# A fused token, attention and expert kernel: tiles mapped over partitions, logits in a score bank, five orders moved

## The chip, the cores and the metric

The kernel runs on one core of a Trainium2 chip. TensorE (PE) multiplies and transposes, VectorE (DVE) and ScalarE (ACT) work on tiles and copy PSUM to SBUF, GpSimd (POOL) takes roots and issues gathers and scatters, SyncE (SP) issues nearly all other DMAs. The metric is the device time of one execution in microseconds (us). Three runs of the kernel before gave 3248.1 to 3254.92, median 3250.62.

## What is computed

64 images of 3x96x96 and 64 texts of 128 tokens of width 256. Patches are normalised, projected and normalised again; with a class token and the text that is 165 tokens an image. Then latent attention, an attention whose queries come from two of eight experts, and a feed-forward layer with two of sixteen experts a token:

```python
x = layernorm(x, ln1_g, ln1_b)
x = jnp.einsum('bhwp,pd->bhwd', x, W) + bias
x = layernorm(x, ln2_g, ln2_b)
...
scores = jnp.einsum('bhqd,bhkd->bhqk', qh, k_rec) / math.sqrt(d)
scores = scores * decay[None, None, :, :]
...
scores = jnp.einsum('bqeh,bkh->beqk', q, k)
scores = scores + jnp.take_along_axis(rel_s, rel_idx[None, None], axis=-1)
out = jnp.einsum('bqeh,ehd,bqe->bqd', ctx, o_w, gates)
return out + jnp.einsum('bqe,ed->bqd', gates, o_b)
...
gates = _topk_gates(x @ gate_w, KF)
h = jax.nn.relu(jnp.einsum('bsd,edh->bseh', x, w1) + b1)
```

## The kernel before

Everything is fp32. Each engine runs its own program, written out by hand; the order of the code is the order of the engine, and semaphores tie the engines together. Images go in pairs (330 tokens), 32 of them. There are five stages, one after the other.

**Patches** (to about 180 us). Four steps of 16 images; a step has six columns of patches (`w`). For a column DVE normalises (`normalize`, L1085), PE transposes it (L1633), ACT scales the six blocks (L823), PE multiplies by the weights (L1623, `embed`), DVE adds the bias out of bank_c or bank_p (L1115) and takes statistics of it (L1119) and of the next step's images (L1068). PE's order is: transposes of column w+1, matmuls of column w. In the first step DVE begins with an addition to the position table `peb` (L1060), behind a wait for all of ACT's loads of constants.

**Latent attention** (to about 1440 us), `latent_pair`: a pair has four quads `t` of four heads. PE makes the scores of a quad in four banks `wide` (L1707); DVE multiplies two of them by the decay (`latent_scores`, L1235) and takes the negated maximum (`latent_max`, L1241), twice a quad; ACT takes exponentials (L872). PE turns the weights of the quad before in six blocks through bank_p and bank_h by turns (`quad_turn`, L1729 and L1726); ACT copies blocks 0 and 2 out (L863), DVE blocks 1, 3, 4 and 5 (`latent_turned`, L1252). Block 5 goes into bank_h once block 3 is copied out. PE then multiplies by the values, and at a pair's end projects (`out_project`, L1763), which DVE adds (L1271, L1273). The next pair's projections are laid between.

**Mixture** (to about 2785 us), `mixture_step`: step k works on pair k (`now`), prepares pairs k+1 (`ahead`) and k+2, and finishes k-1 (`late`). On PE, in a row: scores (L1907), logits of the query gate (L1914), queries of all experts (L1867), turns of the normalised tokens (L1930), logits of the feed-forward gate in bank_h (L1941), three turns of the probabilities in bank_g, bank_h and bank_g (`turn_prob`, L1876, L1876, L1878), keys (L1957), gates turned (L1963), values applied (L1970, L1971), values of the next pair (L1979, L1984), the turn of the first gathered queries (`turn_queries`, L1889 in bank_h), the bias products (L1860 with `ob`), the second turn (L1889 in bank_g), relative scores (L1896), and the outputs (L1860 with `ow`) in two halves. Expert queries go to DRAM (SP, L611) and come back by six gathers of POOL (L770), whose landing L1889 waits for. DVE's copy of the logits out of bank_h is L1398.

**Tiles.** DVE works out (`tile_map`) for each of 180 tiles of 128 routed rows its expert and first row, on one partition with a tile per element: sixteen rounds of compare, add, add (L1566 to L1570). PE meanwhile folds a norm's bias into the first layer (L2048), 32 matmuls of one column. For each tile SP loads rows (L655, L656), PE turns them (L2028) and does both layers (L2036, L2043), POOL scatters (L791). XS semaphores `x_got` limit how far the loads run ahead of the turns.

**Combination** (from about 3066 us). For each pair DVE adds two expert rows to the residual (L1603, L1607); SP loads five pairs ahead (L663, L668) and stores (L681), with a wait for the store before:

```python
                if n:
                    sp.wait_ge(finished, 16 * n)
```

## Time and profile before

| | us |
|---|---|
| median of three runs | 3250.62 |
| profiled execution, its own time | 3249.57 |
| its span | 3247.8 |
| PE busy / DVE busy / ACT busy / POOL busy | 2729.8 / 2344.1 / 1638.2 / 763.7 |
| mean granted PE clock, share of full speed | 0.935 |

Busy time is summed over the span. A timeline row gives start, duration, engine, line, operation and count, and in brackets how long the engine had been idle and what ended that. Matmuls in fp32 leave two records each, a transpose one. The ends of matmuls are modelled, so starts are the better guide. A window row gives the stretch and its length, then busy us and (in brackets) instructions of PE, PE's weight loads, DVE, ACT and POOL, then the granted clock, the mean busy share of the 16 DMA engines, and GB/s.

### The profile page before, as it was taken

To read this page: it belongs to the slowest core of one execution; us is meant where nothing else is said; L and a number is where in the kernel's file an instruction comes from. 1 tells how busy PE (TensorE), PEld (TensorE's weight loads), DVE (VectorE), ACT (ScalarE), POOL (GpSimd) and SP (SyncE) were. 2 spreads that over 40 slices of the span, in tenths; PEclk is the share of its full clock that TensorE was granted. 3 is DMA by queue.
4 is the path that set the end of the run, shared out by engine and by line. 5 is a ranking of instruction groups with operands and counts; after the bars stand their busy time and mean duration, and the time that the engine had idled before them with its cause. 6 is when DMAs were issued, how large, how long until landed. Compare 5 with 4: busy or idle time off the path is not lost.

```text
span 3247.8 us, 62261 instructions
## 1 busy us (share of the span) xinstructions
PE 2729.8 (84%) x21021; PEld 1902.8 (59%) x21021; DVE 2344.1 (72%) x5883; ACT 1638.2 (50%) x5659; POOL 763.7 (24%) x871
## 2 busy tenths in 40 slices
PE   3759999999999999859999999999999998799600
PEld 2435666666666666536666666666666666677500
DVE  3538888888888888826777777777777776666544
ACT  2328778777877778713444444444444442355300
POOL 0000000000000000012333333333333332376500
PEclk9869999999999999979999999999999998799855
DMA  7110110001100110034454444444444443466676
GB/s 200 44 33 14 29 37 27 27 26 35 31 27 27 29 37 27 18 115 128 144 153 138 145 141 148 145 146 147 145 147 145 140 148 110 121 201 186 195 246 221
DMA packets 240581, 342.77 MB, mean 106 GB/s; under 512 B 34439, under 2 KB 207346, under 8 KB 235914
## 3 DMA queue, kind: packets, MB, share of 16 engines
q1 hardware_dynamic: 210058, 278.98, 28.8%
q0 software_dynamic: 27072, 57.96, 5.7%
q8 instruction: 171, 2.80, 0.4%
q10 hardware_dynamic: 3136, 1.84, 0.3%
q14 instruction: 144, 1.18, 0.1%
HBM read 182.61 MB, written 160.25 MB: 106 GB/s over the span
## 4 chain that ended last, share of the span: by engine, by line
PE 31%; DVE 9%; DMA 8%; issue 4%; POOL 1%; ACT 1%; SPq 0%; POOLq 0%; DVEq 0%
PE wide L1860 7%; PE bank_p L1867 3%; DMA out<-arena 3%; PE bank_c L1867 3%; PE wide L1907 2%; DMA expert_queries<-arena 2%; PE bank_p L2036 2%; PE bank_c L2036 2%; PE wide L1896 2%; DVE arena L1333 2%; DVE arena L1434 1%; DMA arena<-token_rows 1%; DMA arena<-expert_queries,qidx 1%; DVE arena L1432 1%; DVE arena L1431 1%
## 5 line engine op out<-in xcount | busy, mean ns | idle before, releaser
L872 ACT ACTIVATE arena<-arena 128x165 f32<-128x165 f32 x1536 | 646.1, 425 | 125.0 <-DVE arena L1241 125.0
L1235 DVE TENSOR_TENSOR arena<-wide,decay 128x990 f32<-128x990 f32 x256 | 302.9, 1183 | 102.8 <-PE wide L1707 102.8
L1860 PE MATMUL wide<-ow,arena 128*110 128x256 f32 x1536 | 347.6, 383 | 8.4 <-DVE arena L1434 7.0
L1860 PEld LDWEIGHTS wide<-ow,arena 128*110 128x110 f32 x1536 | 264.7, 176 | 79.6 <-DVE arena L1434 20.0
L1241 DVE TENSOR_REDUCE arena<-arena 128x6 f32<-128x990 f32 x256 | 300.4, 1173 | 0.1
L720 POOL COPY arena<-arena 128x192 f32<-128x192 f32 x128 | 41.0, 351 | 1077.2 <-DVE arena L1257 1077.2
L872 ACT ACTIVATION_READ_ACCUMULATOR arena<-arena 128x1 f32 x1536 | 291.8, 190 | 0.0
L770 POOL DMA_INDIRECT arena<-expert_queries,qidx x192 | 200.2, 1043 | 129.2 <-DMA expert_queries<-arena 77.9
L1252 DVE COPY arena<-bank_h 128x384 f32<-128x384 f32 (+1 forms) x384 | 210.1, 547 | 2.0 <-PE bank_h L1729 1.8
L747 POOL DMA_INDIRECT routed_rows<-xnf,rows_u x192 | 192.4, 1002 | 61.8 <-issue 56.1
L791 POOL DMA_INDIRECT token_rows<-arena x180 | 176.7, 982 | 93.9 <-issue 54.8
L1707 PE MATMUL wide<-arena 32*128 32x165 f32 (+1 forms) x4096 | 197.7, 341 | 0.0
L774 POOL TENSOR_TENSOR rsB<-veB,neghalf 110x3 f32<-110x3 f32 x32 | 49.0, 1532 | 605.2 <-DVE veB L1487 605.2
L1867 PE MATMUL bank_p<-qw,arena 128*110 128x512 f32 x384 | 186.3, 608 | 0.0
L1867 PE MATMUL bank_c<-qw,arena 128*110 128x512 f32 x384 | 181.3, 594 | 0.0
L863 ACT COPY arena<-bank_p 128x384 f32<-128x384 f32 (+1 forms) x256 | 121.9, 476 | 96.2 <-PE bank_p L1726 49.0
L1017 ACT ACTIVATE arena<-bank_c,lnw 128x330 f32<-128x330 f32 x32 | 20.1, 627 | 289.2 <-PE bank_c L2017 289.2
L1707 PEld LDWEIGHTS wide<-arena 32*128 32x128 f32 (+1 forms) x4096 | 111.1, 158 | 88.2 <-issue 80.3
L1431 DVE TENSOR_TENSOR arena<-arena,masks 128x1320 f32<-128x1320 f32 x64 | 97.7, 1527 | 73.6 <-ACT arena L990 73.5
L1729 PE MATMUL bank_h<-ident,arena 128*128 128x128 f32 x768 | 128.9, 277 | 18.0 <-DVE arena L1252 18.0
L1729 PE MATMUL bank_p<-ident,arena 128*128 128x128 f32 x768 | 141.0, 293 | 0.9 <-DVE arena L1273 0.6
L1867 PEld LDWEIGHTS bank_c<-qw,arena 128*110 128x110 f32 x384 | 67.8, 177 | 99.3 <-issue 99.3
(265 smaller groups left out, 6211.5 us busy)
## 6 DMA issues: line engine op xcount, KB each, us to landing
expert_queries<-arena SPq DMA_DIRECT2D x96, 440.0 KB
masks<-onehot_rows SPq DMA_DIRECT2D x32, 1320.0 KB, 8.1
rel_span<-arena SPq DMA_DIRECT2D x64, 493.5 KB, 3.9
arena<-routed_rows SPq DMA_DIRECT2D x180, 128.5 KB
arena<-token_rows SPq DMA_DIRECT2D x64, 330.0 KB
h_rows<-arena SPq DMA_DIRECT2D x32, 330.0 KB
arena<-h_rows SPq DMA_DIRECT2D x32, 330.0 KB
arena<-rel_span SPq DMA_DIRECT2D x128, 82.5 KB
```

Of the source, the lines that this page charges most:

```text
L747: pool.indirect_dma_start(routed_dram[:, :], bass.IndirectOffsetOnAxis(ap=rows_u[:, 3 * k + j:3 * k + j + 1], axis=0), xnf[:, par, k, j, : ...
L770: pool.indirect_dma_start(qg[:, c, s, :].bitcast(U32), None, query_dram[:, :], bass.IndirectOffsetOnAxis(ap=qidx[:, 3 * c + s:3 * c + s + ...
L791: pool.indirect_dma_start(token_dram[:, :], bass.IndirectOffsetOnAxis(ap=xg[:, k % XG, D:ROW].bitcast(U32), axis=0), ysb[:, k % 4, :], Non ...
L872: last = nc.scalar.activation(row, row, ACT.Exp, bias=lmax[:, place, 3 * (j % 2) + s:3 * (j % 2) + s + 1], scale=1.0, accum_out=sums[:, s, ...
L1235: nc.vector.tensor_tensor(lsc[:, place].rearrange("p s (h k) -> p h s k", h=2), both, same, ALU.mult).then_inc(ls_taken, 1)
L1241: nc.vector.tensor_reduce(lmax[:, place, :].rearrange("p (h s) -> p h s", h=2), lsc[:, place].rearrange("p s (h k) -> p h s k", h=2), AX.X ...
L1252: nc.vector.tensor_copy(o, b).then_inc(lt_dve, 1)
L1431: link(nc.vector.tensor_tensor(own, spread(cxs[:, 0, :], EA // 2), masks[:, 0, e:e + EA // 2, :], ALU.mult))
L1707: last = mm(banks[j][row:row + rows, s * SEQ:(s + 1) * SEQ], qT[32 * j:32 * j + 32, par, t // 2, col:col + rows], kT[32 * j:32 * j + 32, p ...
L1729: last = nc.tensor.transpose(TURN[i % 2][:, s * 128:(s + 1) * 128], lsc[:, 2 * q + j // 2, s, h:h + 128], I[:])
L1860: i = mm(ACC[j // 2][0:TT, (j % 2) * D:(j % 2 + 1) * D], lhs(j), rhs, start=seq_start and j != 1, stop=last_, skip_group_check=True)
L1867: last = mm((PT, CT)[h][0:TT, :], x1T[:, c, j * TT:(j + 1) * TT], qw[:, c, 4 * h:4 * h + 4, :].rearrange("p e d -> p (e d)"), start=c == 0 ...
```

## The change

Seven edits.

1. Patches: in the first step, the wait for the constants and the addition to `peb` stand behind the first statistics; in every step `normalize(step, w + 2)` stands ahead of the wait for column w's matmuls.
2. Latent: DVE's copy of block 3 stands ahead of the second score product of a quad.
3. Mixture: the logits of the feed-forward gate go into bank 0 of `wide`. They wait for DVE to have taken the scores there, the second turn of the probabilities waits for nothing of theirs, and the value products wait for their copy.
4. Mixture: the bias products stand ahead of the first turn of the queries.
5. Map: tiles lie on partitions (two columns of 128), experts in the free dimension. Two compares, two products and two sums give expert and row; four matmuls with the identity bring them to one partition in bank_p, and two copies convert them.
6. XS is 5, not 6.
7. Combination: `finished` is two semaphores, a store waits for the one two before it, and the loads of a pair are issued one store later.

```diff
-XS = 6
+XS = 5
...
-                if n:
-                    sp.wait_ge(finished, 16 * n)
-                sp.dma_start(rows[n * PAIR:(n + 1) * PAIR, :].rearrange("(c p) d -> p c d", p=TT), rsd[:, n % DEEP]).then_inc(finished, 16)
-                if n >= 1 and n + DEEP - 1 < pairs:
-                    load_residual(n + DEEP - 1)
-                    load_outputs(n + DEEP - 1)
...
+                if n >= 2:
+                    sp.wait_ge(finished[n % 2], 16 * (n // 2))
+                sp.dma_start(rows[n * PAIR:(n + 1) * PAIR, :].rearrange("(c p) d -> p c d", p=TT), rsd[:, n % DEEP]).then_inc(finished[n % 2], 16)
+                u = n - 2
+                if u >= 0 and u + DEEP < pairs:
+                    load_residual(u + DEEP)
+                    load_outputs(u + DEEP)
...
-            dve.wait_ge(patch_in, PLOADS)
-            link(nc.vector.tensor_tensor(peb[:], peb[:], spread(tln2b[0:PR, :], GRID), ALU.add))
...
             patch_variances(0)
+            dve.wait_ge(patch_in, PLOADS)
+            link(nc.vector.tensor_tensor(peb[:], peb[:], spread(tln2b[0:PR, :], GRID), ALU.add))
...
+                    if w + 2 < GRID:
+                        normalize(step, w + 2)
                     dve.wait_ge(pmm, u + 1)
                     nc.vector.tensor_tensor(ytok[step % 2][:, w, :], (CT, PT)[u % 2][0:PR, 0:D], tbias[0:PR, :], ALU.add).then_inc(padd, 1)
-                    if w + 2 < GRID:
-                        normalize(step, w + 2)
...
-                    if now:
-                        latent_scores(n, t, 1, k)
                     if turned:
                         latent_turned(n, t, 3)
                     if now:
+                        latent_scores(n, t, 1, k)
                         latent_max(n, t, 1)
...
+                for g in range(2):
+                    link(nc.vector.tensor_scalar(past[:, g, :], upto[:, 0, :], tnum[:, g:g + 1], None, ALU.is_le))
+                    link(nc.vector.tensor_scalar(found[:, 1, g:g + 1], tnum[:, g:g + 1], float(FT), first_row[:, 0:1], ALU.mult, ALU.add))
+                linked()
+                for g in range(2):
+                    link(nc.vector.tensor_tensor(gone[:, g, :], past[:, g, :], step_c[:], ALU.mult))
+                link(nc.vector.tensor_reduce(found[:, 0, :], past[:, :, 0:EF - 1], AX.X, ALU.add))
+                linked()
+                link(nc.vector.tensor_reduce(shift[:], gone[:], AX.X, ALU.add))
+                linked()
+                nc.vector.tensor_tensor(found[:, 1, :], found[:, 1, :], shift[:], ALU.add).then_inc(map_ready, 1)
+                dve.wait_ge(tail_pe, 2)
+                link(nc.vector.tensor_copy(who_u[:], PT[0:1, 0:2 * 128]))
+                nc.vector.tensor_copy(start_u[:], PT[0:1, 2 * 128:4 * 128]).then_inc(map_ready, 1)
...
                     pe.wait_ge(x2f_ready, at(pe, n * 2))
+                    if now:
+                        pe.wait_ge(sc_taken, n * 2 + 1)
                     for j in range(3):
                         for c in range(HALF):
-                            last = mm(HB[0:TT, j * EF:(j + 1) * EF], x2T[:, c, j * TT:(j + 1) * TT], fgatew[:, c, :], start=c == 0, stop=c == 1)
+                            last = mm(banks[0][0:TT, j * EF:(j + 1) * EF], x2T[:, c, j * TT:(j + 1) * TT], fgatew[:, c, :], start=c == 0, stop=c == 1)
...
-                    if late:
-                        pe.wait_ge(fg_taken, at(pe, n * 1))
-                    else:
+                    if not late:
                         pe.wait_ge(gl_taken, at(pe, n + 2))
                     turn_prob(n, 1)
...
                     wait_all(pe, (pt_taken, n * 3 + 3), (vm_ready, n * 2 + 2))
+                    if late:
+                        pe.wait_ge(fg_taken, n)
...
-            last.then_inc(fold_done, 1)
+            last.then_inc(tail_pe, 1)
+            pe.wait_ge(map_ready, 1)
+            for v in range(2):
+                for g in range(2):
+                    last = mm(PT[0:1, (2 * v + g) * 128:(2 * v + g + 1) * 128], found[:, v, g:g + 1], I[:], start=True, stop=True, skip_group_check=True)
+            last.then_inc(tail_pe, 1)
```

DVE in the patches, from the end of the first statistics into the first columns, before (the image tiles and the results lie in `arena`, a column's matmuls come in bank_c or bank_p):

```order
L1060 TENSOR_TENSOR arena<-arena 96x1536
L1068 BN_STATS arena<-arena 96x6 x12
L1073 BN_AGGR arena<-arena 96x2 x6
L1077 TENSOR_SCALAR arena<-arena 96x6
L1085 TENSOR_SCALAR arena<-arena 96x768 x2
L1115 TENSOR_TENSOR arena<-bank_c,arena 96x256
L1085 TENSOR_SCALAR arena<-arena 96x768
L1119 BN_STATS arena<-arena 96x6
```

DVE at the same place after the change (its line numbers differ by a few):

```order
L1067 BN_STATS arena<-arena 96x6 x12
L1072 BN_AGGR arena<-arena 96x2 x6
L1076 TENSOR_SCALAR arena<-arena 96x6
L1103 TENSOR_TENSOR arena<-arena 96x1536
L1084 TENSOR_SCALAR arena<-arena 96x768 x3
L1118 TENSOR_TENSOR arena<-bank_c,arena 96x256
L1120 BN_STATS arena<-arena 96x6
```

The addition of 1536 columns has gone behind the statistics, and the third normalisation (now in x3) stands ahead of the first sum.

DVE in the latent stage, the last quad of a pair, before:

```order
L1235 TENSOR_TENSOR arena<-wide,decay 128x2x3x165
L1252 COPY arena<-bank_h 128x384
L1241 TENSOR_REDUCE arena<-arena 128x6
L1219 TENSOR_TENSOR arena<-bank_g,maskr 74x4x4x16 x2
L1235 TENSOR_TENSOR arena<-wide,decay 128x2x3x165
L1252 COPY arena<-bank_h 128x384
L1241 TENSOR_REDUCE arena<-arena 128x6
L1252 COPY arena<-bank_p 128x384
```

DVE in the same quad after the change:

```order
L1236 TENSOR_TENSOR arena<-wide,decay 128x2x3x165
L1253 COPY arena<-bank_h 128x384
L1242 TENSOR_REDUCE arena<-arena 128x6
L1220 TENSOR_TENSOR arena<-bank_g,maskr 74x4x4x16 x2
L1253 COPY arena<-bank_h 128x384
L1236 TENSOR_TENSOR arena<-wide,decay 128x2x3x165
L1242 TENSOR_REDUCE arena<-arena 128x6
L1253 COPY arena<-bank_p 128x384
```

The second copy out of bank_h, block 3, has changed places with the second score product; the second maximum and all behind it stand where they stood.

PE in a mixture step, from the values of the next pair to the relative scores, before:

```order
L1979 MATMUL bank_c<-vw,arena 128x128 x8
L1984 MATMUL bank_p<-vw,arena 74x128 x4
L1889 MATMUL bank_h<-ident,arena 128x128 x3
L1860 MATMUL wide<-ob,gatesT 110x256 x3
L1889 MATMUL bank_g<-ident,arena 128x128 x3
L1896 MATMUL wide<-relT,arena 128x129 x6
```

PE at the same place after the change:

```order
L1983 MATMUL bank_c<-vw,arena 128x128 x8
L1988 MATMUL bank_p<-vw,arena 74x128 x4
L1862 MATMUL wide<-ob,gatesT 110x256 x3
L1891 MATMUL bank_h<-ident,arena 128x128 x3
L1891 MATMUL bank_g<-ident,arena 128x128 x3
L1898 MATMUL wide<-relT,arena 128x129 x6
```

The three bias products have moved ahead of the first turn of the queries. The logits of edit 3 keep their place on PE; only their bank and the waits around them are others.

## Rows read from the trace of the kernel before

**Rows 1.** Windows of the mixture and of the tiles, columns as above.

```profile
1440.00:2710.00 1270.00, 1213.88 (x6502) 867.54 (x6502) 957.79 (x3094) 510.02 (x1326) 474.08 (x486) 0.98 0.48 144
...
2810.00:3066.00 256.00, 233.58 (x1438) 188.03 (x1438) 161.04 (x534) 133.20 (x360) 176.73 (x180) 0.97 0.64 192
```

**Rows 2.** Timeline of DVE's start, and landing times of image loads.

```profile
32.07 1.75 DVE L1060 TENSOR_TENSOR arena<-arena 96x1536 f32<-96x1536 f32 x1 [32.07 <-DMA arena<-in_pe]
...
41.70 1.27 DVE L1085 TENSOR_SCALAR arena<-arena 96x768 f32<-96x768 f32 x2 [1.54 <-POOL arena L696]
...
DMA to landing us min/median/max: 5.0/8.2/16.3
```

**Rows 3.** Timeline of a patch column; PE's waits (us, times, longest).

```profile
56.90 0.71 PE L1633 MATMUL wide<-ident,arena 96*128 96x96 f32 x6 [1.10 <-DVE arena L1085]
...
57.45 2.76 PE L1623 MATMUL bank_c<-arena 128*96 128x256 f32 x12
...
PE wide L1633 <- DVE arena L1085: 74.9, 20, 42.5
```

**Rows 4.** Waits of PE from 200 to 1400 us.

```profile
PE bank_h L1726 <- DVE arena L1252: 33.5, 63, 0.7
```

**Rows 5.** Timelines of PE and DVE at the start of a latent pair.

```profile
802.54 0.52 PE L1726 MATMUL bank_h<-ident,arena 128*74 128x128 f32 x3 [0.66 <-DVE arena L1252]
...
804.62 1.03 PE L1763 MATMUL bank_p<-wo,arena 128*110 128x256 f32 x4
...
816.53 0.52 PE L1726 MATMUL bank_p<-ident,arena 128*74 128x128 f32 x3 [0.41 <-ACT arena L863]
...
803.49 0.54 DVE L1252 COPY arena<-bank_p 128x384 f32<-128x384 f32 x1
...
807.17 1.19 DVE L1235 TENSOR_TENSOR arena<-wide,decay 128x990 f32<-128x990 f32 x1 [0.77 <-PE wide L1707]
```

**Rows 6.** Waits of PE from 1460 to 2690 us.

```profile
PE bank_h L1876 <- DVE glog L1398: 22.2, 29, 0.8
...
PE bank_h L1889 <- DMA arena<-expert_queries,qidx: 7.9, 15, 1.9
```

**Rows 7.** Timelines and chain (last row) in one mixture step.

```profile
2132.78 0.48 ACT L976 COPY arena<-bank_g 128x384 f32<-128x384 f32 x1 [4.51 <-PE bank_g L1876]
...
2133.51 0.55 PE L1876 MATMUL bank_h<-ident,arena 128*128 128x128 f32 x3 [0.77 <-DVE glog L1398]
...
2133.89 0.49 PE L1878 MATMUL bank_g<-ident,arena 128*74 128x128 f32 x3
...
2139.70 1.04 PE L1984 MATMUL bank_p<-vw,arena 128*74 128x128 f32 x8
...
2141.34 1.54 PE L1860 MATMUL wide<-ob,gatesT 8*110 8x256 f32 x6
...
2142.81 0.55 PE L1889 MATMUL bank_g<-ident,arena 128*128 128x128 f32 x3
...
2139.55 1.37 POOL L770 DMA_INDIRECT arena<-expert_queries,qidx  x1 [0.30 <-issue]
...
2138.31 2.45 DMA arena<-expert_queries,qidx
```

**Rows 8.** Timeline of PE and chain (last row) around the map.

```profile
2786.30 13.81 PE L2048 MATMUL bank_c<-lnw,w1b 128*128 128x1 f32 x64 [2.15 <-DVE rows_u L1202]
...
2810.79 1.06 PE L2036 MATMUL bank_p<-arena 128*128 128x128 f32 x4
...
2806.11 0.48 SPq L655
```

**Rows 9.** A window of the combination, and its last stores.

```profile
3110.00:3140.00 30.00, 0.00 (x0) 0.00 (x0) 14.51 (x35) 0.00 (x0) 0.00 (x0) 0.50 0.75 246
...
3232.57 11.90 SPq L681 DMA_DIRECT2D out<-arena  x4
```

**Rows 10.** Waits of SP from 2815 to 3060 us.

```profile
SPq L655 <- PE wide L2028: 12.3, 18, 2.3
```

More of the change, by code:

```diff
@@ L309, in early_fusion @@
         yrow = within("sum", [TT, DEEP, TOP, 3, D])
-        tnum = sb("tnum", [1, tiles])
-        past = sb("past", [1, tiles])
-        who = sb("who", [1, tiles])
-        start = sb("start", [1, tiles])
-        who_u = sb("who_u", [1, tiles], U32)
-        start_u = sb("start_u", [1, tiles], U32)
+        tnum = sb("tnum", [128, 2])
+        past = sb("past", [128, 2, EF])
+        gone = sb("gone", [128, 2, EF])
+        found = sb("found", [128, 2, 2])
+        shift = sb("shift", [128, 2])
+        who_u = sb("who_u", [1, 2 * 128], U32)
+        start_u = sb("start_u", [1, 2 * 128], U32)
         cnt_u = sb("cnt_u", [128, EF], U32)
@@ L458, in early_fusion @@
         summed = sem("summed")
-        finished = sem("finished")
+        finished = [sem(f"finished{b}") for b in range(2)]
         WLOADS = PLOADS = 0
@@ L531, in _ @@
             load(ones[:], t["ones"])
-            load(tnum[:], t["tile_numbers"][0:1, 0:tiles])
+            load(tnum[:], t["tile_numbers"])
             load(dest[:].rearrange("p n k j -> p (n k j)"), t["token_numbers"])
@@ L678, in _ @@
                 sp.wait_ge(summed, 3 * n + 3)
-                if n:
-                    sp.wait_ge(finished, 16 * n)
-                sp.dma_start(rows[n * PAIR:(n + 1) * PAIR, :].rearrange("(c p) d -> p c d", p=TT), rsd[:, n % DEEP]).then_inc(finished, 16)
-                if n >= 1 and n + DEEP - 1 < pairs:
-                    load_residual(n + DEEP - 1)
-                    load_outputs(n + DEEP - 1)
-            sp.wait_ge(finished, 16 * pairs)
+                if n >= 2:
[5 more added lines that the diff above has]
+                    load_outputs(u + DEEP)
+            for b in range(2):
+                sp.wait_ge(finished[b], 16 * ((pairs - b + 1) // 2))
         @block.gpsimd
@@ L1024, in _ @@
             every_step(act, mixture_step)
-            act.wait_ge(fold_done, 1)
+            act.wait_ge(tail_pe, 1)
             for c in range(HALF):
@@ L1993, in mixture_step @@
                     into_tiles(False, lambda j: gatesT[:, par, j * TT:(j + 1) * TT], ob[:, :], True)
+                if ahead:
+                    pe.wait_ge(oh_turned, at(pe, n + 2))
+                    turn_queries(n + 1, 0)
                 if ahead:
```

28 lines of the change are left out of this document (6 added, 22 removed).

## The prediction

> **What bounds the kernel now.** I read the windows by stage first, then for each stage what PE waits for, then the timeline around each wait, and last the DMA share of the end. In the mixture PE is busy 1213.88 of 1270 us [rows 1]: whatever takes a wait off PE there takes it off the span, and moves within PE's cover are free. The latent stage runs the same way, its 32 pairs cut by short waits of PE for a copy by DVE [rows 4]. The patch stage is a ring PE, ACT, PE, DVE in which PE stands still 1.10 us in every column [rows 3]. The combination at the end is a DMA stage: share 0.75 and 246 GB/s, flat [rows 9].
>
> The profiled execution took 3249.57 us (span 3247.8 and 1.8 around it), 1 us under the median of 3250.62. The sum is made on 3249.57. A change under 0.2% (6.5 us) can't be told from none here.
>
> **Start.** DVE's first addition (position table and bias, L1060) waits for a load until 32.07 and lasts 1.75; statistics follow, and the first normalisation starts at 41.70 [rows 2]. The change puts the statistics and the root ahead of the addition. They need only the images, asked for at once and landing in 16.3 at the most [rows 2]; statistics, aggregates and root take 41.70 - 33.82 = 7.9 and so fit ahead of 32.07. The first normalisation then starts at 33.8. PE and ACT wait for the same load of constants, so it can't be sooner. **-7.9**, bounds -4 (images landing late) and -7.9.
>
> **Columns.** The transposes of column w+2 wait for DVE's L1085, which is queued behind L1115, which waits for column w's matmuls: 1.10 us of PE idle in each [rows 3]. With L1085 ahead of that wait, the normalised column is ready while PE is still in the matmuls of column w. A column then costs PE its transposes and 2.76 us of matmuls, about 3.3 for 4.4. What is late next: ACT's features and DVE's four operations of a column, both under 2.5 us and beside PE. Four columns of a step have it, in four steps: 16 x 1.10 = **-17.6**. The table agrees: 74.9 us in 20 waits, less 42.5 at the start, leaves 32.4, of which the three later step starts are the long ones [rows 3]. Bounds -12 (the images of a later step not in on time: SP still issues weights when the third group could be asked for) and -18.
>
> **Latent.** DVE's copy of the fourth turned block (L1252, out of bank_h) now stands ahead of the second score product (L1235, about 1.1 us). PE waits for that copy before it may turn the sixth block: 33.5 us in 63 waits, two in a pair [rows 4]. The two differ. At the end of a pair (802.54, 0.66 us [rows 5]) PE goes on to the output projection, whose last part starts at 804.62 and may not start before DVE's copy of bank_p, which begins at 803.49 and lasts 0.54, to 804.03 [rows 5]. So 0.59 of it is got. DVE then waits 0.77 for PE's scores at 807.17 [rows 5] and takes the whole of it. In the pair's first quad the 0.4 us is not got: a little later, at 816.53, PE waits 0.41 for ACT's copy [rows 5], and ACT comes there from a row of exponentials that starts with DVE's maximum, which does not move. The maximum itself comes as before, since copy and product both stand ahead of it in either order. 31 x 0.6 = **-18.6**. The other side: where PE has not turned the fourth block when DVE gets to it, DVE now stands with the product behind it, 0.5 us at the second quad; after that comes DVE's wait for the same quad's fifth block, which covers it. Bounds 0 and -33.5.
>
> **Mixture.** The gate logits leave bank_h for bank 0 of the scores, so PE's second turn of the probabilities no longer waits for DVE's copy of them: 22.2 us in 29 steps [rows 6], 0.77 each. Not all is got: the third turn reuses bank_g and waits for ACT's copy of the first, 2132.78 + 0.48 = 2133.26, where it starts at 2133.89 now [rows 7]: 0.6. The new wait on the copied logits before the value products is over by 2133.5 and stands a key projection later: free. The bias products (L1860, 2142.81 - 2141.34 = 1.5 us) go ahead of the first turn of the queries, which waits for gathered rows in half the steps, 7.9 us [rows 6]. PE comes to this place at 2140.7 - 0.6 = 2140.1, does the bias products to 2141.6 and the first turn to 2142.0; the last gather is issued at 2139.55 and one takes 2.45 to land [rows 7], so 2142.0 too. The second turn starts at 2142.0 for 2142.81. That is 0.8 in a step that had the DMA wait, 0.6 in one that had none, and less where a gather is slow. DVE's chain after it (clipping, masks, second half of outputs) starts from PE's relative scores and comes along. I take 0.6 x 30 = **-18**. Bounds: -2 (gathers some tenths later) and -30 (both waits whole).
>
> **Map of tiles.** Some 50 operations on one partition become ten on 128, four matmuls and two copies. DVE alone would save most of the 17 us. But in PE's order the four matmuls stand behind the fold of the first-layer weights, 2786.30 + 13.81 = 2800.1 [rows 8], which is not touched. Two matmuls of 128 columns take 1.06 at the pace that PE has after it [rows 8], four 2.1; two copies out of PSUM at most 0.54 each [rows 5]. The map is there at 2803.3 for 2806.1: **-2.8**; bounds -1 and -4. Without the fold in front it would be some 12.
>
> **Tiles.** One semaphore less in the ring (XS 6 to 5) lets a load start one tile later. SP waited for PE's turns in only 18 of 180 loads, 12.3 us [rows 10], so the depth seldom binds, and PE shows no wait for a tile. A tile is 256 / 180 = 1.42 us [rows 1], so five still give 7. **+1**; bounds 0 and +12, the waits doubled.
>
> **Combination.** Before, a store had to land before the next was issued. Now two run, and a pair's loads are issued one store later, so one store more is under way and one pair's loads less. The engines' share is 0.75 and does not move [rows 9]: the transfers already fill what they are given, and a pair's four transfers of 330 KB (1.35 MB) at 246 GB/s are 5.5 us. So only the ends gain: the last four stores are issued over 11.9 us [rows 9], some 3.9 apart, and one such gap goes; the lull after the first five pairs shrinks by about 1. **-5**; bounds 0 and -10. The Trainium skill, DMA: Bandwidth & Descriptors, section "Why a DMA increments its semaphore by 16 and not by 1", states that a transfer is cut over the largest number of engines up to 16 that divides its slowest dimension: for 110 partitions 11, so a second store would share the same engines as the first. By that rule the steady part gives 0 and the trace's flat share agrees; by overlap alone it would give the 50 us of the rival below.
>
> Sum: -7.9 - 17.6 - 18.6 - 18 - 2.8 + 1 - 5 = -68.9; 3249.6 - 68.9 = 3180.7, with the median's 1 us **3181**.
>
> **Rivals.**
> (a) ACT or DVE take over in the latent stage: the 0.6 us appears again as a wait for another copy. For it: the 0.41 for ACT at 816.53. Against: DVE's 0.77 of idle time right after. 3200.
> (b) In the mixture the gathers set the second turn as before. For it: both come to 2142.0. Then only some 3 us of 18 stay: 3196. With (a), 3214.
> (c) Two stores do overlap, and the ring of five sets the pace: a load of up to 8 us and the sums of 2.6 over three pairs, 3.5 us for 5.5, 25 pairs: 3131. Against: the flat 0.75.
> (d) Slower: in the latent stage DVE stands in every quad for the fourth turned block, with the score product, and so PE's next scores, behind it. Price 0.54 for the copy and 0.5 for the wait, 128 quads: +133, and -18.6 lost, so 3333. It decides from 0.4 us exposed per quad (50 us of other gains / 128). Against: at 807.17 it is DVE that waits for PE's scores, 0.77 us, and not PE for the product [rows 5].
> (e) Nothing moves since each wait removed is followed by one of the same length: 3250.
>
> **Chances.** The forecast 0.66, (a) alone 0.12, (b) alone 0.10, both 0.04, (c) 0.03, (d) 0.03, (e) 0.02. The likeliest has its own range, 3165 to 3195. The range with (a) and (b) and the bounds of start and columns: 3160 to 3210. Faster 0.95, same 0.02, slower 0.03.
>
> **What would show it.** Start: first L1085 near 34. Columns: the wait of PE for L1085 down to the four step starts, columns 3.3 us apart. Latent: the wait of bank_h's sixth block for DVE gone, pairs 0.6 shorter, the wait for ACT's copy larger. Mixture: no wait for the logits' copy, a new one of about 0.3 for ACT's copy before the third turn, none for the gathers but small ones, steps 0.6 shorter. Map: the fold unchanged and the map's matmuls right behind it. Combination: share still 0.75, pairs still 5.5 apart. Wrong if a stage's pace stays while its wait is gone, or if tiles take over 1.5 us.

## The result and the profile after

| | before | changed | ratio |
|---|---|---|---|
| device time, median of 4 runs each | 3252.77 us | 3203.53 us (3199.13 to 3211.57) | 0.9847, 95% interval 0.983 to 0.9865 |
| profiled execution | 3249.57 us | 3204.75 us | |
| its span | 3247.8 us | 3203.0 us | |

The change makes the kernel 1.5% faster. The time is inside the range (3160 to 3210) and outside the likeliest case's own (3165 to 3195); that it fell into the range is in part luck, as the stages show. Stage by stage, on the two profiled executions (a stage is read from the first or last instruction of one line to that of the next):

| stage | forecast | measured | what ends it |
|---|---|---|---|
| start | -7.9 | -8.0 | first normalisation, 41.70 to 33.72 |
| columns | -17.6 | -22.5 | last addition of the class row, 181.33 to 150.82, less the start |
| latent | -18.6 | -9.1 | from the first store of h_rows to the last |
| mixture | -18 | **+9.6** | first to last copy of the gate logits by DVE, 1265.1 to 1274.7 |
| map | -2.8 | -3.4 | rows_u to start_u |
| tiles | +1 | -3.1 | start_u to the last scatter |
| combination | -5 | -10.4 | last scatter to the end, 183.4 to 173.0 |

(They add up to -46.9; the edges between stages give back 2, and -44.8 is what the profiled executions differ by. "Gate logits" are here those of the query gate, `glA`, which the change doesn't touch.) The table rests on one execution each. The kernels below whose code for a stage is that of the changed kernel show how far the stage scatters: latent 1089.8 to 1091.4 us (ten), mixture 1270.8 to 1276.0 (five), tiles 251.8 to 255.7 (twelve), combination 168.0 to 172.9 (nine). Against the one execution of the kernel before, the mixture's loss is so 6 to 11 us, the combination's gain 10 to 15.

Windows of the changed kernel, for the latent stage, the mixture and the tiles:

```profile
core 0: us, PE busy (x) PEld busy (x) DVE busy (x) ACT busy (x) POOL busy (x), PEclk, DMA share, GB/s
175.00:1370.00 1195.00, 1095.57 (x12273) 708.97 (x12271) 991.16 (x1590) 917.89 (x3772) 67.97 (x160) 0.98 0.11 30
1400.00:2670.00 1270.00, 1208.15 (x6440) 865.57 (x6440) 951.51 (x3064) 506.48 (x1312) 486.21 (x481) 0.98 0.47 143
2778.00:3034.00 256.00, 234.24 (x1440) 187.56 (x1440) 159.50 (x538) 133.12 (x360) 177.46 (x180) 0.97 0.64 193
```

In 1270 us of mixture PE is busy 1208.15, where it was 1213.88 [rows 1]: it stands still more, not less. Now what PE waits for there, then in the latent stage (line, tile, releaser, us in total, times, longest):

```profile
PE bank_g L1891 <- DMA arena<-expert_queries,qidx: 19.5, 23, 1.0
PE bank_g L1878 <- DVE arena L1393: 9.2, 29, 0.5
PE bank_h L1891 <- DMA arena<-expert_queries,qidx: 9.1, 23, 0.5
PE bank_g L1880 <- ACT arena L977: 7.3, 30, 0.2
```

```profile
PE bank_p L1728 <- ACT arena L864: 22.2, 35, 1.5
PE bank_h L1731 <- DVE arena L1253: 18.2, 61, 0.3
PE bank_p L1765 <- DVE arena L1253: 11.4, 30, 0.4
PE bank_g L1661 <- ACT arena L831: 10.0, 31, 3.1
```

The wait for the logits' copy of [rows 6] is gone, as meant. In its place the turns of the queries wait for gathered rows, 28.6 us for 7.9. In the latent stage the 33.5 us of [rows 4] are gone; new are 11.4 us ahead of the output projection's last part (L1765, 0.38 in each pair) and most of the 10.0 at L1661 (0.23 in each pair; one wait of 3.1 was there before), and the wait for ACT's copy (L1728) is 22.2 for 17.0. The 18.2 us at L1731 are no news: the same wait was 18.0 before (L1729).

The patch stage, first DVE and then PE (start, duration, idle time before and its end):

```profile
12.27 5.61 DVE L1067 BATCH_NORM_STATS2 arena<-arena 96x6 f32<-96x384 f32 x12 [12.27 <-DMA arena<-in_x]
...
32.04 1.75 DVE L1103 TENSOR_TENSOR arena<-arena 96x1536 f32<-96x1536 f32 x1 [13.36 <-DMA arena<-in_pe]
33.72 1.26 DVE L1084 TENSOR_SCALAR arena<-arena 96x768 f32<-96x768 f32 x2
```

```profile
47.35 0.66 PE L1635 MATMUL wide<-ident,arena 96*128 96x96 f32 x6
47.84 2.76 PE L1625 MATMUL bank_c<-arena 128*96 128x256 f32 x12
50.44 0.66 PE L1635 MATMUL wide<-ident,arena 96*128 96x96 f32 x6
```

The statistics run while the table's load is under way. A column is 3.09 us (50.44 - 47.35) for 4.41, with no idle time in it.

**Where the mixture lost.** Two steps of the changed kernel side by side, GpSimd's last gathers of a step (the fourth, fifth and sixth, and then the fifth and sixth) with DVE's masked products (`masked`). First a step of 41.2 us, GpSimd and then DVE:

```profile
2019.73 0.94 POOL L771 DMA_INDIRECT arena<-expert_queries,qidx  x1 [0.30 <-issue]
2020.98 2.03 POOL L771 DMA_INDIRECT arena<-expert_queries,qidx  x1 [0.30 <-issue]
2023.32 1.14 POOL L771 DMA_INDIRECT arena<-expert_queries,qidx  x1 [0.30 <-issue]
```

```profile
2020.66 1.53 DVE L1431 TENSOR_TENSOR arena<-arena,masks 128x1320 f32<-128x1320 f32 x1 [1.58 <-ACT arena L991]
2022.11 1.53 DVE L1432 TENSOR_TENSOR arena<-arena,masks 128x1320 f32<-128x1320 f32 x1
```

And a step of 40.0 us:

```profile
1569.23 0.94 POOL L771 DMA_INDIRECT arena<-expert_queries,qidx  x1 [0.62 <-issue]
1570.48 1.14 POOL L771 DMA_INDIRECT arena<-expert_queries,qidx  x1 [0.30 <-issue]
```

```profile
1569.27 1.53 DVE L1431 TENSOR_TENSOR arena<-arena,masks 128x1320 f32<-128x1320 f32 x1 [1.76 <-ACT arena L991]
1570.72 1.53 DVE L1432 TENSOR_TENSOR arena<-arena,masks 128x1320 f32<-128x1320 f32 x1
```

In the second the fifth gather starts 0.04 us ahead of the masked product and lasts 0.94. In the first it starts 0.32 behind it and lasts 2.03: it ends 0.90 behind 2022.11, where the second product starts, as long as a whole gather takes alone. It looks as if a gather that finds a product running begins only at that product's end. The sixth then starts 24.6 us into its step (2023.32 - 1998.70, PE's first score), where it starts at 23.2 in the good one (1570.48 - 1547.3), and PE's second turn waits for its rows. Of the 29 steps with all six gathers and the product in the trace, 7 have a short fifth gather (latest start 22.01 us into the step), 22 a long one (earliest start 22.03); the product starts at 21.97. Before the change it started at 22.52, and 28 of 30 fifth gathers, the latest at 22.62, were short. The product starts sooner because PE runs sooner: ACT's copy, which the product waits for, follows PE's last product with the values (L1971 before, L1975 now), and that starts 21.03 us into the step for 21.58. The saving was there, and moved DVE in front of GpSimd.

The step's length has a second source of scatter, TensorE's clock. In 8 of 30 steps of the changed kernel, and in 7 of 30 before, the granted clock falls from 1.00 to 0.50 (from 2.4 to 1.2 GHz) for 3 to 7 us, and the step is 1.1 to 2.5 us longer. Steps at the full clock are 39.98 us with a short fifth gather and 41.1 with a long one: the late gather costs 1.1 us. Summed over the 30 steps the clock is low for 31 us in the changed kernel and for 24 before, so some 3 us of the mixture's loss (half of the difference, as an estimate) are the clock's.

### The profile page after: what moved, and what is told of

Its sections match the earlier page's. It is cut to its first block and busy times, and to the rows that moved or that the text cites. A ratio compares the mean times of both kernels' runs of the same rounds, so it can differ in the third digit from the quotient of the medians.

```text
span 3203.0 us, 62268 instructions
## 1 busy us (share of the span) xinstructions
PE 2733.8 (85%) x21029; PEld 1907.0 (60%) x21029; DVE 2337.8 (73%) x5843; ACT 1639.0 (51%) x5659; POOL 780.8 (24%) x871
## 5 line engine op out<-in xcount | busy, mean ns | idle before, releaser
L721 POOL COPY arena<-arena 128x192 f32<-128x192 f32 x128 | 40.7, 348 | 1068.4 <-DVE arena L1258 1068.4
L771 POOL DMA_INDIRECT arena<-expert_queries,qidx x192 | 217.4, 1132 | 127.8 <-DMA expert_queries<-arena 76.3
L1731 PE MATMUL bank_h<-ident,arena 128*128 128x128 f32 x768 | 128.8, 277 | 18.2 <-DVE arena L1253 18.2
L1731 PE MATMUL bank_p<-ident,arena 128*128 128x128 f32 x768 | 140.6, 292 | 1.4 <-DVE arena L1274 0.6
```

The lines of the kernel that those rows point to most:

```text
L771: pool.indirect_dma_start(qg[:, c, s, :].bitcast(U32), None, query_dram[:, :], bass.IndirectOffsetOnAxis(ap=qidx[:, 3 * c + s:3 * c + s + ...
L1731: last = nc.tensor.transpose(TURN[i % 2][:, s * 128:(s + 1) * 128], lsc[:, 2 * q + j // 2, s, h:h + 128], I[:])
```

## The experiments

All are edits of the changed kernel; 3203.5 is what they stand against, 3251.5 to 3252.7 the kernel before in each set. Where the total is too coarse, the stage is read from the profile. Each has 5 runs or more.

**One mixture edit undone at a time.** The gate logits go back to bank_h:

```diff
-    last = mm(banks[0][0:TT, j * EF:(j + 1) * EF], x2T[:, c, ...], fgatew[:, c, :], ...)
+    last = mm(HB[0:TT, j * EF:(j + 1) * EF], x2T[:, c, ...], fgatew[:, c, :], ...)
```

> The changed kernel, but the gate logits go through bank_h again as before; the bias products stay ahead of the turns. Theory A (collision): in the changed kernel the masked product of DVE (L1431) starts 21.97 us into a mixture step, 0.55 sooner than before, and where GpSimd's fifth gather has not started by then, that gather lasts about 2.1 us for 0.94 and the sixth starts at 24.62. With the logits back, L1431 starts at 22.5 again, the fifth gather is ahead of it in nearly every step and lasts 0.94, the sixth starts by 23.7, the mean step is about 40.5 us (41.2 now, 40.9 before): 3203.5 - 20 = 3180 us. Theory B (the bias products do the harm, in PE's order, whatever DVE and GpSimd do): the step stays at 41.2 or grows by the 0.6 us that the logits cost: 3203 to 3222 us.

Measured 3193.8 us (ratio 0.9828, 0.9809 to 0.9846): with half of the mixture's edits taken out the kernel is 10 us faster. The two ratios' intervals overlap, but the mixture is 1265.7 us, under the 1270.8 to 1276.0 of all five executions of the changed code. The product starts at 22.52, 27 of 30 fifth gathers are short, the usual step is 40.53 us, the mean 40.99. The place of the change is as theory A had it, the size half: 40.99 and not 40.5, since in 7 of 30 steps the clock falls. In four of these it falls ahead of the product, which then starts at 24.1 to 24.2, and the step is 42.1 to 42.2.

Then the bias products go back behind the first turn:

```diff
+    turn_queries(n + 1, 0)
     into_tiles(False, lambda j: gatesT[...], ob[:, :], True)
-    turn_queries(n + 1, 0)
```

> The changed kernel, but the bias products stand behind the first turn of the queries again as before; the gate logits stay in the score bank. Theory A (collision between DVE's masked product and the fifth gather): L1431 still starts at 22.0, the sixth gather still starts at 24.62 in most steps, and the first turn, which waits for it, now has nothing in front of it to cover the wait, so the step is 41.2 to 41.9 us: 3204 to 3225 us. Theory B (the bias products do the harm): the step falls by the 0.6 us of the logits against before, to 40.3: 3203.5 - 28 = 3175 us.

Measured 3267.9 us (12 runs; 1.0042, 1.0023 to 1.0062), slower than the kernel before. A's collision is there (product at 21.97, 26 of 30 fifth gathers long, the sixth at 24.63), but A had at most 21.5 us for the wait that is no longer covered, and the loss is 64. One step, PE:

```profile
1970.05 0.52 PE L1891 MATMUL bank_h<-ident,arena 128*128 128x128 f32 x3 [1.92 <-DMA arena<-expert_queries,qidx]
1970.50 2.55 PE L1862 MATMUL wide<-ob,gatesT 8*110 8x256 f32 x6
1972.98 0.90 PE L1891 MATMUL bank_g<-ident,arena 128*128 128x128 f32 x3
1973.67 2.79 PE L1898 MATMUL wide<-relT,arena 128*128 128x129 f32 x12
```

and windows around it:

```profile
1966.00:1970.00 4.00, 2.13 (x20) 1.90 (x18) 3.96 (x3) 0.69 (x2) 3.40 (x2) 1.00 0.14 36
1970.00:1974.00 4.00, 3.95 (x14) 2.71 (x15) 0.53 (x1) 0.58 (x2) 0.00 (x0) 0.61 0.05 16
1974.00:1978.00 4.00, 4.00 (x19) 3.84 (x19) 1.69 (x5) 2.40 (x6) 0.00 (x0) 0.54 0.14 50
```

After 1.92 us without work the granted clock of TensorE falls to 0.50, its lower level of 1.2 GHz, for 6.8 us (0.61 and 0.54 are means over windows that hold some full clock too), and the bias products take 2.55 us for 1.54. So it goes in 26 of 30 steps, which add up to 154 us at the lower level, where the changed kernel has 31. At half the clock the work takes twice as long, so 61 of the mixture's 66 us are the clock's (an estimate, half of 123); the two steps with a long gather and no fall are 41.7 us, as A had it. In the changed kernel, at the same place, the bias products cover the wait, which comes as 0.39 and 0.91 us apart in the step of 1998.70, and the clock stays at 1.00 there. It doesn't always: in the step after it, with gaps of 0.35 and 0.91, it is low as well, though half as long:

```profile
2068.00:2072.00 4.00, 4.00 (x19) 3.56 (x18) 2.04 (x5) 2.67 (x6) 0.00 (x0) 0.57 0.29 105
```

Four ways for the two edits, by the mixture's length (first to last copy of the query gate's logits): none 1265.1 us, bias products alone 1265.7, logits alone 1340.3, both 1274.7. Moving the bias products is worth nothing by itself and 66 us beside the other edit; moving the logits is a loss in either company. Without the logits, what the bias products save at the gathers (waits of 5.0 us for 7.9) comes back as a wait of PE for ACT's copy of the turned queries, 7.9 us in 26 steps.

**The collision made and unmade.** First a delay of DVE that changed nothing: three memsets ahead of the masked product's waits,

```diff
+    for _ in range(3):
+        link(nc.vector.memset(shift[:], 0.0))
+        linked()
     masked(n, 0, k)
```

> The changed kernel with three small dependent memsets on DVE (about 0.2 us each, 0.6 together; nothing reads them) ahead of the masked product of every mixture step: work added and nothing taken away. Theory A (collision): the masked product starts at about 22.5 us, behind the start of the fifth gather in nearly every step; that gather lasts 0.94 again, the sixth starts by 23.7, the step is 40.2 to 40.6 us, and the kernel is faster than the changed one: 3170 to 3185 us. Theory B (bias products): 0 to 0.6 us a step more: 3203 to 3222 us.

Measured 3201.3 us, between the two theories. The memsets fitted under the 1.6 us that DVE waits for ACT there, the product started at 22.03 and not at 22.5, and the run tells A from B by its steps alone: fifth gathers that start by 22.08 are short (11, median step 39.98 us), those from 22.09 on long (18, 42.16; 41.2 in those at the full clock). The bound moved with the product. Nor did a wait of DVE on GpSimd do it:

```diff
+    pool.sem_inc(fifth, 1)        # GpSimd, behind its wait for the last third of the queries
...
+    dve.wait_ge(fifth, n + 2)     # DVE, ahead of the masked product
```

> The changed kernel, but DVE may start its masked product only once GpSimd has passed its wait for the last third of the queries, just ahead of the fifth gather (one more semaphore; one that nothing waits on is given up for it). Theory A (collision): the masked product starts between 22.0 and 22.6 us, the fifth gather lasts 0.94 in every step, the sixth starts at 23.2 to 23.7, and the steps are 40.0 to 40.4 us: 3203.5 - 31 = 3172 us, 3168 to 3180. Theory B (bias products): no change or slower, 3203 to 3210 us.

Measured 3196.9 us (3193.5 to 3205.2), between the two theories again, product at 22.03, 8 of 30 gathers short. The signal comes once the queries are there, but the gather then still stands behind the fourth on GpSimd, 1.25 us apart, and starts after it; the experiment did not do what it was made for. So the delay again, behind the waits:

```diff
     wait_all(dve, (cx_ready, n * 2 + 2), (masks_in, n * 16 + 16))
+    for _ in range(3):
+        link(nc.vector.memset(shift[:], 0.0))
+        linked()
     link(nc.vector.tensor_tensor(own, spread(cxs[:, 0, :], EA // 2), masks[...], ALU.mult))
```

> The changed kernel with three small dependent memsets on DVE (0.2 us each) between the waits of the masked product and the product itself, so that they cannot hide under those waits: L1431 should start at about 22.6 us into a step for 21.97. Theory A (while a masked product of 1.5 us runs, a gather that comes after it has to wait for its end; what starts first holds): the fifth gather, which starts at 21.9 to 22.6 in most steps, comes first again and lasts 0.94; the sixth starts at 23.2 to 23.6 and ends about 0.9 behind the end of the first product, at 24.95 for 25.76; the usual step is 40.6 us for 41.2: 3203.5 - 18 = 3185 us, 3180 to 3192. Theory C (the gathers are slow by themselves in these steps, because of the time at which the queries were stored or of other transfers): 41.2 us or more, 3203 to 3222.

Measured **3185.0 us** (0.9795, 0.9774 to 0.9816), as A said; C is out. DVE and then GpSimd:

```profile
1649.00 0.31 DVE L1433 MEMSET shift<- 128x2 f32 x3 [1.64 <-ACT arena L991]
1649.34 1.53 DVE L1435 TENSOR_TENSOR arena<-arena,masks 128x1320 f32<-128x1320 f32 x1
1650.79 1.53 DVE L1436 TENSOR_TENSOR arena<-arena,masks 128x1320 f32<-128x1320 f32 x1
```

```profile
1649.16 0.95 POOL L771 DMA_INDIRECT arena<-expert_queries,qidx  x1 [0.30 <-issue]
1650.41 1.28 POOL L771 DMA_INDIRECT arena<-expert_queries,qidx  x1 [0.30 <-issue]
```

Work was added to DVE in every step, nothing taken away, and the kernel is 18.5 us faster. The product starts at 22.35; 24 of 30 fifth gathers are short (latest start 22.38), six long (from 22.48 on); the median steps are 40.05 and 42.53 us, the mixture 1256.2 us, 8.9 below before. The clock has no part in it: it is low for 34 us here and for 31 in the changed kernel (five of the six long steps have such a fall; the one without is 41.45).

Then the product in halves, its start left where it was:

```diff
-    link(nc.vector.tensor_tensor(own, spread(cxs[:, 0, :], EA // 2), masks[...], ALU.mult))
-    link(nc.vector.tensor_tensor(cmo, spread(cxs[:, 1, :], EA // 2), masks[...], ALU.mult))
+    for c, o in ((0, own), (1, cmo)):
+        for q in range(0, EA // 2, 2):
+            link(nc.vector.tensor_tensor(o[:, q:q + 2, :], spread(cxs[:, c, :], 2), masks[...], ALU.mult))
```

> The changed kernel, but each masked product (128 x 1320) is two instructions of half the size; the work and its start are the same. Theory A (a waiting gather gets in at the end of the DVE instruction that runs): a gather waits 0.75 us at the most for 1.45, the fifth ends at 23.7 for 24.3, the sixth at about 25.1 for 25.76; the usual step is 40.6 to 40.8 us: 3203.5 - 15 = 3188 us, 3183 to 3195. Theory D (a gather waits until the whole chain of products is through, or DVE and GpSimd have nothing to do with one another): the step stays at 41.2 and the two instructions more cost up to 0.1 us each: 3203 to 3208.

Measured 3190.4 us (0.9805, 0.9783 to 0.9827). The fifth gather again comes behind the product in most steps, but ends at 23.64 for 24.30, the sixth at 25.15 for 25.76: they get in at the end of an instruction half as long. The usual step is 40.7 us. D is out. Taken together, the twelve traces with whole products are sharp: in steps with all six gathers the latest fifth gather that is short starts 0.043 us behind the product, the earliest long one 0.048.

The Trainium skill, SBUF — State Buffer, section "SBUF: two separate sides", tells of a pair of memory ports that DVE (for an instruction with two inputs in SBUF, as the masked product is) and GpSimd share: whichever starts first has it for the whole instruction, and the other waits. The runs agree with one half of it: a gather that comes after the product waits for the product's end. With the other half they don't, and the measurement decides: a gather of 0.94 us that starts up to 0.5 us ahead of the product does not keep it back; the product starts on time and lasts at most 0.08 longer than its 1.53. That it is this port, and nothing else that the two share, was not tried by itself.

**The latent stage.** The edit undone alone:

```diff
-    latent_turned(n, t, 3)
     latent_scores(n, t, 1, k)
+    latent_turned(n, t, 3)
```

> The changed kernel with the latent edit undone alone: the second score product ahead of the copy of the fourth turned block again. From the two traces a pair is 36.2 us with the edit and 36.45 to 36.5 without: theory A (the edit is worth what the pair's period shows): +8 to +9 us in the latent stage, 3212 us. Theory B (the edit is worth the 18.6 us that the prediction gave it, and some 9 us were lost to another part of the change that reaches into the stage): 3222 us.

The total, 3204.6 us (0.9857, 0.9835 to 0.9879), says nothing, since the uncertainty is 6 us and this execution had a mixture 4 us shorter. The stage does: 1098.8 us from first to last store of h_rows, 1089.8 with the edit, 1098.9 before. So +9.0 and theory A; the waits of [rows 4] are back to the digit (33.5 us, 63). Of the 9.0, 1.5 are not the edit's: before, and in l_back, the granted clock falls once in the stage (0.50 from 794.0 to 797.4 us before), in the changed kernel's execution never. The seven executions of the changed code with one such fall have 1091.1 to 1091.4 us, the three with none 1089.8 to 1089.9. Like against like the edit is worth 7.6 us, 0.25 in each pair (36.20 for 36.45). Where the rest went, in the changed kernel, DVE and then PE at the end of a pair:

```profile
765.89 0.75 DVE L1220 TENSOR_TENSOR arena<-bank_g,maskr 74x256 f32<-74x256 f32 x2 [0.63 <-PE bank_g L1698]
766.56 0.54 DVE L1253 COPY arena<-bank_h 128x384 f32<-128x384 f32 x1
767.02 1.18 DVE L1236 TENSOR_TENSOR arena<-wide,decay 128x990 f32<-128x990 f32 x1
768.24 1.18 DVE L1242 TENSOR_REDUCE arena<-arena 128x6 f32<-128x990 f32 x1
769.34 0.55 DVE L1253 COPY arena<-bank_p 128x384 f32<-128x384 f32 x1
```

```profile
767.76 1.89 PE L1765 MATMUL bank_g<-wo,arena 128*110 128x256 f32 x8
770.03 1.09 PE L1765 MATMUL bank_p<-wo,arena 128*110 128x256 f32 x4 [0.38 <-DVE arena L1253]
```

DVE's row of work hangs on PE's L1698 (765.89), not on the copy that moved; the copy of bank_p still stands behind the second maximum. It ends at 769.89, and PE goes on 0.14 later. So that copy goes up too, in the last quad:

```diff
     latent_scores(n, t, 1, k)
+    if t == 3: latent_turned(n, t, 4)
     latent_max(n, t, 1)
-    latent_turned(n, t, 4)
+    if t < 3: latent_turned(n, t, 4)
```

> The changed kernel, but in the last quad of a pair DVE's copy out of bank_p (the fifth turned block) stands ahead of the second maximum (1.17 us) and not behind it. Theory A (the rest of the latent saving went into PE's new wait of 0.38 us ahead of the output projection, for this copy): the wait goes, a pair is 35.8 to 35.9 us for 36.2, 31 x 0.35 = 11: 3192 us. Theory B (the second maximum comes 0.46 us later, with ACT's exponentials and copies behind it, and PE waits for these in the next pair instead): 36.2 us a pair and 3203 us, or up to +0.1 a pair, 3207.

Measured **3184.3 us** (0.9799, 0.9775 to 0.9823). The stage is 1073.8 us, 16.0 shorter where 11 were expected (17.5 against the executions with one fall of the clock, as this one has). The 0.38 us of L1765 were worth 0.54 from start to start, 1.73 us behind the projection's first part for 2.27: the wait is gone, and that of bank_h for DVE's copies fell from 18.2 us to

```profile
PE bank_h L1735 <- DVE arena L1253: 9.5, 32, 0.3
PE bank_p L1735 <- DVE arena L1274: 9.3, 30, 0.6
```

with a new one of 0.3 us a pair behind DVE's L1274. Theory B's later maximum cost nothing.

**Stores and loads.** Two edits undone in stages that lie apart:

```diff
-XS = 5
+XS = 6
...
-    if n >= 2: sp.wait_ge(finished[n % 2], 16 * (n // 2))
+    if n: sp.wait_ge(finished[(n - 1) % 2], 16 * ((n - 1) // 2 + 1))
```

> The changed kernel with two of its edits undone in stages that lie apart: the ring of tile loads has six places again, and in the combination a store is issued only once the store before it has landed (the order of the loads stays). Theory A (the wait for the landing keeps the queue empty for part of each pair): a pair is 5.4 to 5.5 us for 5.1, 246 GB/s for 265, +10 us; Theory B (the order of the loads brings the gain): 5.1 us stays, 0. For the tiles: +1 for the ring of five, as predicted, makes them 1 us shorter here (255.2 us from the map to the last scatter now); if the depth matters as much as its bound, 12 us shorter. With A 3212 us, with B 3202.

Measured 3211.7 us (0.9875, 0.9853 to 0.9898). The combination takes 181.8 us for 173.0: A. But its steady part, at 254 to 257 GB/s and 5.26 us a pair, lies between the 5.11 of the changed kernel and the 5.54 before; the rest of the gain there fits theory B, the order of the loads, which this run kept and no run undid alone. The tiles take 253.9 us; the twelve kernels with five places have 251.8 to 255.7, so the depth of the ring can't be seen, nor can the -3.1 of the table be told from spread. The changed kernel, steady part, and what SP does there:

```profile
3106.00:3136.00 30.00, 0.00 (x0) 0.00 (x0) 14.64 (x36) 0.00 (x0) 0.00 (x0) 0.50 0.75 264
```

```profile
3123.03 1.22 SPq L680 DMA_DIRECT2D out<-arena  x1
3124.29 0.90 SPq L662 DMA_DIRECT2D arena<-resid_rows  x1
3125.23 2.64 SPq L667 DMA_DIRECT2D arena<-token_rows  x2
3127.97 1.22 SPq L680 DMA_DIRECT2D out<-arena  x1
```

264 GB/s at the same share of 0.75 as before with 246 [rows 9]; a store's issue takes 1.22 us for 0.30, and SP's wait for a landing is gone. Before, from 3110 to 3230 us, it was

```profile
SPq L680 <- DMA out<-arena: 60.4, 22, 3.3
```

and from 3065 to 3160 us of the changed kernel SP waits for nothing. The longer issues suggest that the queues are full now, which was not tried. Then the transfers in two parts:

```diff
-    sp.dma_start(rsd[:, n % DEEP], resid_dram[...].rearrange("(c p) d -> p c d", p=TT))
+    for p in ((0, 96), (96, TT)):
+        sp.dma_start(rsd[p[0]:p[1], n % DEEP], resid_dram[...].rearrange(...)[p[0]:p[1]])
```

(the same for the other loads and the store)

> The changed kernel, but every transfer of the combination (110 partitions x 3 rows of 1 KB) is issued as two, one of 96 partitions and one of 14. Theory A (a transfer of 110 partitions is spread over 11 of the 16 DMA engines, as the share of 0.75 and the four transfers of 1.28 us each in a pair suggest; 96 and 14 go over 16 and 14): of 120 rows' time in a pair 84 are left, a pair takes 3.6 us for 5.1 and 265 GB/s become 375, with the issues of SP (8 of 0.45 us, 3.6) as the next bound: 3203.5 - 45 = 3158 us, 3150 to 3175. Theory B (the memory gives this core 265 GB/s, however the rows are spread): 5.1 us a pair, 3203 us, or slower by the issues, up to 3215.

Measured **3171.9 us** (0.975, 0.9728 to 0.9771). Windows:

```profile
3065.00:3090.00 25.00, 0.00 (x0) 0.00 (x0) 13.70 (x33) 0.00 (x0) 0.00 (x0) 0.50 1.08 309
3090.00:3115.00 25.00, 0.00 (x0) 0.00 (x0) 14.38 (x34) 0.00 (x0) 0.00 (x0) 0.50 1.09 316
```

The share goes from 0.75 to 1.09 and the rate to 310 GB/s: B is out. A share over 1 shows that it counts packets' time, which can overlap, and is no share of engines at work. The rise fits the rule of the Trainium skill, DMA: Bandwidth & Descriptors, section "Why a DMA increments its semaphore by 16 and not by 1", that the prediction cites: 110 partitions go over 11 engines, 96 over 16. It isn't shown that this is the cause, since the edit also puts twice as many transfers under way; two parts of 55 partitions would tell. The rate is 310 and not the 375 of A, and a pair takes 4.4 us for 5.1. What holds it was not tried, but SP's eight issues of a pair now take 3.95 of the 4.4 us (0.96 for the store, 0.92 and 2.07 for the loads, from 3091.68 to 3096.07), so they are the nearest suspect.

**Together.** First delay, halves and the cut transfers:

> The changed kernel with the delay of the masked product and its halves (both as tried apart), and with the combination's transfers cut into 96 and 14 partitions. If the causes are independent, -18.6 from the first and -31.7 from the last add up, and the halves shorten the steps whose fifth gather is still late (6 in 30, 1.3 us each, half of it): 3203.5 - 18.6 - 31.7 - 4 = 3149 us, 3142 to 3156. If the two mixture edits spoil one another (two more instructions on DVE, 0.1 us each): 3155 to 3165.

Measured 3166.3 us (0.9743, 0.9718 to 0.9767), in the second case: the usual step is 40.3 us for 40.05 with the delay alone, and the mixture 1264.0 us for 1256.2 (the clock is low for 44 us for 34, which makes some 5 of the 7.8). The halves help only where the delay doesn't reach. Without them, and with the copy of bank_p moved:

> The changed kernel with the three alterations that made it faster apart, and without the halves of the masked products, which cost 0.2 us a step beside the delay: the masked product 0.4 us later (mixture 1256.2 us for 1274.7), the copy out of bank_p ahead of the second maximum in the last quad (latent stage 1073.8 for 1089.8), and the transfers of the combination as 96 and 14 partitions (147.5 us for 173). They lie in three stages. If they add up by stage: -18.5 - 16.0 - 25.5 = -60: 3143 us, 3138 to 3150. If a faster latent stage or mixture brings back the late gathers (a step of 41.2 us in more than 6 of 30): 3155 to 3162.

Measured **3149.3 us** (0.9682, 0.9657 to 0.9708): 3.2% below the kernel before and 54 us below the changed one. Of the 60 expected some 6 are missing; this mixture took 1269.3 us for 1256.2, with 8 of 30 fifth gathers late for 6, and with the clock low for 51 us for 34, which is the larger part (8 or 9 us, half of the difference, as an estimate). Whether a given step is good still hangs on tenths of a microsecond.

## Why the prediction was right or wrong, point by point

- **Start**: as worked out, 33.72 for 33.8.
- **Columns**: the mechanism was right, the size small: 1.32 us a column and not 1.10, 16 x 1.32 = 21.1 of the 22.5. Taking the idle time alone left out that transposes and matmuls back to back also run closer: the matmuls start 0.49 behind the transposes for 0.55, and the next transposes 0.16 before the recorded end of 2.76.
- **Latent**: the term was more than twice too large (7.6 us and 1.5 of the clock for 18.6). The failed step is "so 0.59 of it is got": it took the bank_p copy's end (804.03) as fixed and PE as ready to go at it. PE started 0.14 after the copy's end, and that copy came 0.13 later behind L1220 in the new order (3.45 us for 3.32). Some 0.3 of 0.6 was left, and l_copy_up shows that this copy was the bound. This is rival (a) in part, with DVE and not ACT behind it. In the first quad the forecast held: the 0.41 came back as 0.23 at L1661 and 0.16 more at L1728, both for ACT.
- **Mixture**: the sign was wrong. The failed steps are "moves within PE's cover are free" and "the last gather is issued at 2139.55", a time that it kept fixed while PE, ACT and DVE moved ahead: the masked product came 0.55 us sooner and got ahead of the fifth gather, and the sixth then started 24.6 us into its step for 23.5 before. The row with the gather times [rows 7] was used for one gather's landing only. Rival (b) had the place (the gathers set the second turn) and not the price: it let them stay where they were. m_delay2, m_split_mask and the sharp bound in each run show that a running product holds a gather up, and that this makes the step longer. And putting the bias products ahead was costed at 0.6 to 0.8 with the other edit; it is worth 0 without it and spares PE most of the falls of its clock with it, a price that the prediction had not seen.
- **Map**: -3.4 for -2.8, the fold in front as said (13.81 us, the map's matmuls right behind it).
- **Tiles**: +1 was put on an effect that no run can show.
- **Combination**: at least twice as large as forecast, and from the steady part (5.11 us a pair for 5.54), not from the ends. The failed step is "the transfers already fill what they are given", drawn from the flat share: the share is the same 0.75 at 246 and at 264 GB/s, so it did not say that the queues were full. The sentence that the flat share agrees with 0 for the steady part fell with it. Rival (c) had the sign of it, at a fifth of its price (0.43 us a pair for 2.0).
- **Rivals (d) and (e)**: DVE's idle time in the latent stage held, nobody stood behind the turned block.

The forecast of -69 became -45 in the profiled execution: 37 were lost in the mixture and the latent stage, and columns, combination, map and tiles gave back 15. That the total stayed in the range is in part luck: without those 15, which no step had foreseen, it would have been some 3219. And 3203.5 lies near the 3200 of rival (a) alone, whose mechanism made only part of it.

## What to carry to other kernels

Where a step is a fixed dance of engines, a wait taken off one of them moves all that follow it, and what they may run into are instructions of an engine that shares nothing with them in the program: look, for each engine that comes sooner, at what another one starts within a few tenths of a microsecond. Where TensorE's clock falls after an idle gap, the gap costs more than its length: one of 1.9 us for 1.3 in two pieces cost 3 us a step here. Whether it was the length or the sum that did it was not tried. For a DMA stage compare bytes per second and not shares, and ask over how many engines a transfer of its shape is spread.

## What was not expected of the hardware

- A gather that starts 0.05 to 0.12 us behind the recorded start of a masked product of 1.53 us on DVE takes 2.2 to 2.3 us; one that starts by 0.04 behind it takes 0.94 or 0.95, and costs the product at most 0.08.
- An idle gap of 1.92 us on PE brought the granted clock from 1.00 to 0.50 for the next 6.8 us; after gaps of 0.39 and 0.91 with 1.5 us of work between it stayed at 1.00 in one step, and after 0.35 and 0.91 it fell to 0.50 for 3.4 us in the next.
- 330 rows of 1 KB as 110 partitions go at 264 GB/s and a share of 0.75; as 96 and 14 at 310 GB/s and 1.09.
